# The last mixture of experts rebuilt: weights resident, picks placed by one-hot products, a chunked end, and routing products two blocks behind

## The diff under test

- Routing, in all four mixtures: the product with b2 for block t - 2 is issued after the transpose of block t, not the one for block t right behind its own transpose. In route3 the transposed weights sit in a ring of four blocks, the normed x is added in the eviction, and the small weights load during layer norm 7.
- Weights: w2 of all 16 experts starts to load in layer norm 7, w1 of 6 experts in routing, of the other 10 in the sort. w1 lies over x, xn and xT; x and xn are written to HBM before.
- Sort: the table is built on chip. DVE makes one-hot rows and one-hot tiles in five groups of ten picks per partition, and 50 bf16 products add them up in PSUM; nothing is scattered or read back.
- Loop: fully written out, expert numbers read four at a time, index columns used in place. DVE copies the expert's w1 (128 x 1024 f32) to one of two buffers. Gathers have six buffers; stores follow four tiles behind.
- End: weighing and norm in five chunks of five blocks, with x reloaded from HBM and a store for each chunk. Rows in HBM are ordered so that one partition's 25 rows lie together.

```diff
@@ expert_weights, TensorE
-                for t in range(NB):
+                for t in range(NB + 2):
                     if t >= 2:
                         pe.wait_ge(emptied, t - 1)
-                    pe.transpose(S.ps[0:n, 2 + t % 2, 0:P], comb[:, t, :], S.ident[0:P, 0:P]).then_inc(turned, 1)
-                    if b2 is not None:
-                        pe.wait_ge(emptied, t + 1)
-                        if t >= 4:
-                            pe.wait_ge(added, t - 3)
-                        pe.matmul(S.ps[0:P, 4 + t % 4, 0:D], comb_t[0:n, t * P:(t + 1) * P], b2_s[:],
+                    if t < NB:
+                        pe.transpose(S.ps[0:n, 2 + t % 2, 0:P], comb[:, t, :], S.ident[0:P, 0:P]).then_inc(turned, 1)
+                    u = t - 2
+                    if b2 is not None and u >= 0:
+                        if u >= 4:
+                            pe.wait_ge(added, u - 3)
+                        pe.matmul(S.ps[0:P, 4 + u % 4, 0:D], comb_t[0:n, (u % ring) * P:(u % ring + 1) * P], b2_s[:],
                                   start=True, stop=True).then_inc(biased, 1)
@@ sort_picks, GpSimd
-                for c in range(PC):
-                    pool.indirect_dma_start(
-                        out=S.picks, out_offset=bass.IndirectOffsetOnAxis(ap=addr[:, c:c + 1], axis=0),
-                        in_=flat[:, c:c + 1], in_offset=None).then_inc(written, 16)
@@ sort_picks, TensorE
+                for g in range(PC // C):
+                    pe.wait_ge(placed, g + 1)
+                    for c in range(C):
+                        ins = pe.matmul(S.ps[:, 5, 0:2 * T], at_row[:, g % 2, c, :],
+                                        at_tile[:, g % 2, c].rearrange("p a t -> p (a t)"),
+                                        start=g + c == 0, stop=g * C + c == PC - 1)
+                    ins.then_inc(taken, 1)
@@ sort_picks, VectorE
+                for g in range(PC // C):
+                    cols = slice(g * C, (g + 1) * C)
+                    if g >= 2:
+                        dve.wait_ge(taken, g - 1)
+                    ch.step(dve.tensor_tensor(at_tile[:, g % 2, :, 0, :], bc_mid(iota_t[0:P], C), bc(hi[:, cols], T),
+                                              ALU.is_equal))
+                    ch.step(dve.tensor_tensor(at_row[:, g % 2], bc_mid(S.iota[0:P, :], C), bc(pos[:, cols], 128),
+                                              ALU.is_equal))
+                    ch.sync()
+                    ch.link(dve.tensor_tensor(at_tile[:, g % 2, :, 1, :], at_tile[:, g % 2, :, 0, :],
+                                              bc(col[:, cols], T), ALU.mult))
+                    ch.link(dve.tensor_scalar(at_tile[:, g % 2, :, 0, :], at_tile[:, g % 2, :, 0, :], part[:], None,
+                                              ALU.mult))
+                    dve.sem_inc(placed, 1)
@@ picked_experts, GpSimd (RR, LAG = 6, 4)
+                for n in range(T + LAG):
+                    if n < T:
+                        if n >= RR:
+                            pool.wait_ge(turned, n - RR + 1)
+                        pool.indirect_dma_start(
+                            out=rows[:, n % RR, :], out_offset=None, in_=S.rows_b,
+                            in_offset=bass.IndirectOffsetOnAxis(ap=node_of[:, n:n + 1], axis=0))\
+                            .then_inc(gathered[n % RR], 16)
+                    m = n - LAG
+                    if m >= 0:
+                        pool.wait_ge(evacuated, m + 1)
+                        pool.indirect_dma_start(
+                            out=S.choices, out_offset=bass.IndirectOffsetOnAxis(ap=pick_of[:, m:m + 1], axis=0),
+                            in_=y[:, m % U, :], in_offset=None).then_inc(stored[m % U], 16)
@@ picked_experts, TensorE: per step n transposes of tile n, product 1 of n - 1, product 2 of n - 2, as before
@@ picked_experts, VectorE
+                dve.wait_ge(w1_in, 32)
+                for n in range(T + 2):
+                    if n < T:
+                        if n % U == 0:
+                            chosen = experts_of(dve, n)
+                        if n >= 2:
+                            dve.wait_ge(first, n - 1)
+                        dve.tensor_copy(aside[:, n % 2], w1[:, bass.ds(chosen[n % U], 1)].rearrange(
+                            "p a k f -> p (a k) f")).then_inc(set_aside, 1)
...
@@ weigh_and_norm, SyncE (CHUNKS = 5, C = 5)
+                for c in range(CHUNKS):
+                    sp.dma_start(z[:, blocks(c)], choices[:, blocks(c)]).then_inc(z_in[c], 16)
+                for c in range(CHUNKS):
+                    sp.wait_ge(ended, c + 1)
+                    sp.dma_start(rows_out[:, blocks(c), :], S.x[:, blocks(c), :]).then_inc(stored, 16)
```

More of the change, by code:

```diff
@@ L1165, in expert_weights @@
         n_loads = 1 + (bias is not None) + (b2 is not None)
+        if early:
+            loaded = early_in
         per_bank = 512 // n
@@ L1170, in _ @@
             def _(sp):
-                sp.dma_start(w[:], weights.rearrange("(k p) e -> p k e", p=128)).then_inc(loaded, 16)
-                if bias is not None:
-                    sp.dma_start(b_row[:], row(bias)).then_inc(loaded, 16)
-                if b2 is not None:
-                    sp.dma_start(b2_s[:], b2).then_inc(loaded, 16)
+                if not early:
+                    sp.dma_start(w[:], weights.rearrange("(k p) e -> p k e", p=128)).then_inc(loaded, 16)
+                    if bias is not None:
+                        sp.dma_start(b_row[:], row(bias)).then_inc(loaded, 16)
+                    if b2 is not None:
+                        sp.dma_start(b2_s[:], b2).then_inc(loaded, 16)
+                if on_sync:
+                    on_sync(sp)
                 if edges:
@@ L1213, in _ @@
                     act.wait_ge(turned, t + 1)
-                    act.copy(comb_t[0:n, t * P:(t + 1) * P], S.ps[0:n, 2 + t % 2, 0:P]).then_inc(emptied, 1)
+                    if t >= ring:
+                        act.wait_ge(biased, t - ring + 1)
+                    r = t % ring
+                    act.copy(comb_t[0:n, r * P:(r + 1) * P], S.ps[0:n, 2 + t % 2, 0:P]).then_inc(emptied, 1)
             @block.vector
@@ L2668, in sort_picks @@
         cum, pos = sb("cum", [P, NE3, PC]), sb("pos", [P, PC])
[L2669 to L2674, removed]
+        hi_i, hi = sb("hi_i", [P, PC], I32), sb("hi", [P, PC])
+        part, col, pad = sb("part", [P, 1]), sb("col", [P, PC]), sb("pad", [128, T])
+        number, none, half_i, half = sb("number", [128, T]), sb("none", [128, T]), sb("half_i", [128, T], I32), sb("half", [128, T])
+        consts, dve_step, counted, ranks, placed, taken, numbered = (
+            sem(x) for x in ("consts", "dve_step", "counted", "ranks", "placed", "taken", "numbered"))
         with nc.Block() as block:
@@ L2677, in _ @@
             def _(sp):
[L2678 to L2685, removed]
+                begin(sp)
             @block.gpsimd
@@ L2780, in picked_experts @@
[L2780 to L2788, removed]
+        rows = sb("rows", [128, RR, D])
@@ new lines, in picked_experts, with experts_of @@
+        hid, bias = sb("hid", [128, 2, KF, 128]), sb("bias", [128, U, KF])
+        gathered, stored = [sem(f"gathered{u}") for u in range(RR)], [sem(f"stored{u}") for u in range(U)]
+        turned, turned_out, set_aside, bias_in, first, hidden, second, evacuated = (
+            sem(x) for x in ("turned", "turned_out", "set_aside", "bias_in", "first", "hidden", "second",
+                             "evacuated"))
+        def experts_of(eng, n):
+            _, values = nc.values_load_multi_w_load_instructions(
+                expert_of[0:1, n:n + U], engines=[eng.engine], min_val=0, max_val=NE3 - 1,
@@ L2789, in expert, with _ @@
                 skip_runtime_bounds_check_because="the sort of the picks counts the starts of experts 1 to NE3 - 1 "
                                                   "that lie at or below the tile")
-            return e
-        def run(eng, *stages):
-            pipeline(eng, *stages, groups=PICK_TILES)
+            return values
+        with nc.Block() as block:
+            @block.gpsimd
+            def _(pool):
+                pool.wait_ge(rows_out, 16)
+                for n in range(T + LAG):
[12 more added lines that the diff above has]
+                            in_=y[:, m % U, :], in_offset=None).then_inc(stored[m % U], 16)
+                for u in range(U):
+                    pool.wait_ge(stored[u], T // U * 16)
+            @block.tensor
+            def _(pe):
+                chosen = {}
+                pe.wait_ge(w2_in, 16)
+                for n in range(T + 2):
+                    if n % U == 1 and n < T:
+                        chosen[n // U] = experts_of(pe, n - 1)
+                    if n < T:
+                        pe.wait_ge(gathered[n % RR], (n // RR + 1) * 16)
+                        if n >= 2:
+                            pe.wait_ge(turned_out, n - 1)
```

(137 more changed lines are left out.)

244 lines of the change are left out of this document (99 added, 145 removed).

## The program it belongs to

```python
x = x + _L3_ffn_ref(_layernorm(x, axis=-1)[None], gate_w, gate_b, w1, b1, w2, b2, gamma, beta)[0]
# _L3_ffn_ref, in words, on t = layernorm(x):
#   logits = t @ gate_w + gate_b                       16 experts, the best 2 taken
#   pair   = softmax of the two best logits
#   f      = sum of pair[j] * (relu(t @ w1[e_j] + b1[e_j]) @ w2[e_j] + b2[e_j])     w1: 256x512, w2: 512x256
#   result = layernorm(t + f) * gamma + beta
```

## The kernel as it stood

| | |
|---|---|
| time, median of 3 | 7966.09 us |
| profiled execution: its time / its span | 7955.46 us / 7953.7 us |
| PE, DVE, ACT, POOL busy, share of the span | 67%, 51%, 29%, 45% |
| PE, DVE, ACT, POOL busy, us | 5350.1, 4084.3, 2345.2, 3544.8 |
| mean granted TensorE clock | 0.805 of full speed |
| read from and written to HBM | 483.04 MB, 141.49 MB |
| layer norm 7 begins | 7145.1 us |
| the loop's first gather / last scatter | 7362.1 us / 7797.3 us |

### Profiler output for the unedited kernel

One profiled execution on the slowest core, in us unless ns is written; L12 is line 12 of the kernel. 1 busy time (PEld: TensorE's weight loads), 2 busy tenths in 40 slices (PEclk: granted clock), 3 DMA queues, 4 the chain that ended last, 5 costly groups with the idle time before them and its releaser, 6 DMA issues. The chain is left out here.

```text
span 7953.7 us, 87747 instructions
## 1 busy us (share of the span) xinstructions
PE 5350.1 (67%) x22602; PEld 3800.8 (48%) x22603; DVE 4084.3 (51%) x11595; ACT 2345.2 (29%) x4603; POOL 3544.8 (45%) x3280
## 2 busy tenths in 40 slices
PE   2876677777469767787985777389945645653771
PEld 1544456656246544454543555356534434432661
DVE  9102688888832477744566777811244444452003
ACT  1222444444112233311114555423212212210220
POOL 4767777777530177700004555000047727733330
PEclk9998777777669889997996777689977777665885
DMA  1443443333220466600002223000023323322431
GB/s 53 119 108 95 119 113 109 110 111 109 59 87 25 54 182 187 179 15 5 11 7 81 73 72 73 6 12 12 8 84 101 103 54 101 103 45 59 131 122 66
DMA packets 412706, 628.69 MB, mean 79 GB/s; under 512 B 160612, under 2 KB 281543, under 8 KB 412426
## 3 DMA queue, kind: packets, MB, share of 16 engines
q0 software_dynamic: 176192, 350.67, 17.2%
q1 hardware_dynamic: 236234, 275.07, 11.5%
HBM read 483.04 MB, written 141.49 MB: 79 GB/s over the span
## 5 line engine op out<-in xcount | busy, mean ns | idle before, releaser
L748 POOL DMA_INDIRECT conv_rows<-rows_b,end_dst x832 | 819.1, 985 | 1251.0 <-SPq L2502 998.1
L780 DVE TENSOR_TENSOR acc<-acc,ps 125x257 f32 (+1 forms) x1664 | 702.3, 422 | 740.0 <-PE ps L2548 571.5
L2548 PE MATMUL ps<-conv_rows,conv_weight_of 128*125 128x256 f32 x1664 | 622.9, 554 | 534.5 <-DMA conv_rows<-rows_b,end_dst 366.1
L2548 PEld LDWEIGHTS ps<-conv_rows,conv_weight_of 128*125 128x125 f32 x1664 | 470.0, 290 | 687.5 <-issue 421.1
L748 POOL DMA_INDIRECT hyp_rows<-rows,end_dst x416 | 412.6, 992 | 831.0 <-SPq L2012 491.5
L311 POOL DMA_INDIRECT records_src<-by_src_edge_stage,by_src_edge_slot x400 | 556.7, 1392 | 502.1 <-DMA by_src_edge_stage<-edge_rows 383.5
L475 POOL DMA_INDIRECT records_dst<-front_back,front_dst_addr x400 | 502.6, 1256 | 268.2 <-issue 268.2
L748 POOL DMA_INDIRECT gat_rows<-rows,end_dst x416 | 503.3, 1210 | 218.7 <-issue 113.4
L1374 PE MATMUL ps<-xT,experts_w 128*128 128x500 f32 (+1 forms) x1344 | 546.9, 544 | 56.7 <-DMA experts_w<-in_L_ffn_w 33.0
L748 POOL DMA_INDIRECT mpnn_rows<-rows_b,end_src x416 | 457.1, 1099 | 278.1 <-POOLq L1566 151.7
L1528 ACT ACTIVATE experts_hid<-ps,experts_consts 128x500 f32<-128x500 f32 (+1 forms) x448 | 302.4, 678 | 935.3 <-PE ps L1374 828.5
(11 more groups left out here) (559 smaller groups left out, 10551.9 us busy)
## 6 DMA issues: line engine op xcount, KB each, us to landing
mpnn_edge<-records_src SPq DMA_DIRECT2D x104, 512.0 KB, 4.0
edge_rows<-front_edge_ring SPq DMA_DIRECT2D x100, 503.9 KB
by_src_edge_stage<-edge_rows SPq DMA_DIRECT2D x100, 503.9 KB
xT<-in_L_ffn_w SPq DMA_DIRECT2D x68, 512.0 KB
conv_rows<-rows_b,end_dst POOLq DMA_INDIRECT x832, 2.8
front_attr<-in_edge_attr SPq DMA_DIRECT2D x100, 125.0 KB
rows_b<-acc SPq DMA_DIRECT2D x3, 3125.0 KB
second_w<-in_L_ffn_w SPq DMA_DIRECT2D x1, 8192.0 KB
```

Source lines behind the costliest of these rows:

```text
L748: pool.indirect_dma_start(out=rows[:, n % U, t, :], out_offset=None, in_=table, in_offset=bass.IndirectOffsetOnAxis(ap=ends[:, n * G + t:n ...
L780: dve.tensor_tensor(here, here, S.ps[0:P, t % banks, 0:width], ALU.add).then_inc(added, 1)
L2548: pe.matmul(S.ps[0:P, t, 0:D], weight_of[:, q.slot, t, :], rows[:, q.slot, t, :], start=True, stop=True).then_inc(summed, 1)
```

## Expected

Stages with barriers add up, and gathers bound the last mixture's loop; savings of 155 (loop), 63 (sort), 58 (end), 60 (routing) and 3 (small weights), 339 us off 7966, gave 7627, forecast 7630 us, 8 in 10 between 7565 and 7710.

## Measured

Run time went down by 3.8%.

The changed kernel takes 7665.16 us (median of 8 runs, 7656.16 to 7667.86) against 7965.37 us of the kernel before in the same series: a ratio of 0.9624, 95% interval 0.9612 to 0.9635, 300 us less. That is 35 us more than the 7630 us forecast, and inside the range of 7565 to 7710.

A forecast was written before the change was run, and what follows sets the result against it.

The forecast's parts named there:

- The loop: Loop over the 68 tiles no longer waits for gathers: 3.8 to 4.0 us a tile, some 275 us; 155 us saved.
- The danger named: Loop: DVE's w1 copies and GpSimd's descriptor writing stall each other, half clock; 11 us a tile, kernel 8010 us; slower: 0.03.
- The sort: Sort before the loop: 89 us of waiting for the scattered table go, one-hot operations add about 21; 63 us saved.
- Small weights loaded early: Before the last routing: loading the small routing weights early was to give 3 us.
- The end: From last scatter to end: 156 us become about 98, the store mostly hides, DVE's 70 us stay; 58 us saved.
- Routing two blocks behind: Four routings: blocks 1.86 us apart become about 1.25, set by TensorE's work at half clock; 15 us each, 60 us.

## Review

### Why the prediction was right, and where it was too good

The kernel was predicted 339 us faster (4.3%) and became 300 us faster (7965.4 to 7665.2 us, 3.8%). The main cause is the loop over the tiles, which became 174 us shorter because TensorE no longer waits for gathered rows. The direction, this cause and the range held. Of the five terms two were too small (loop and sort, by 26 us together), two too large (end and routing, by 32) and one had the wrong sign (the small weights, by 30); that the total came within 35 us owes something to errors that offset each other.

**The loop, 155 us predicted, 174 measured. This is the main cause of the result.** The prediction said that the loop over 68 tiles was bound by its row gathers, and that with six row buffers and w1 resident one tile would follow the other in 3.8 to 4.0 us, some 275 us in all. (From 436 us that leaves 161, not the 155 of its sum.) It was 3.74 us a tile, 261.5 us in all against 435.2. The wait was named rightly, but not what removes it. What held it was GpSimd's order of work, not latency alone: with stores three tiles behind the gathers each gather stood behind the store of a product that had ended only one tile before the gathered rows were needed, and copies of index columns with a wait each added about 1 us before every gather and every store. Putting back the lag of three alone made the loop 320.2 us and the kernel 7726.5 us; putting back the copies too made the loop 440.9 us and the kernel 7859.6 us, with all weights still resident. These two undo 179 us of the loop, all that it had gained, and 194 of the kernel's 300 us. So what the prediction credited, six buffers and resident weights, gives next to nothing by itself: the lag of four and the index columns used in place, which the change also has and the prediction did not name, made its term come true. No run changed the number of buffers alone; by the order of the program four would do, as tile n - 4 has been turned before the store that stands ahead of gather n is let through. The strongest other reading, that the gain came from keeping w1 on chip, is out: with w1 loaded from HBM for each tile but gathers ahead, the loop took 266.5 us and the kernel 7678.8 us.

The prediction summed TensorE's waits (116 us inside the loop) and a pace at full clock. The gain beyond the waits is 56 us less busy time for the same 1768 instructions, most of it by the clock: 0.86 granted in the loop before, 0.98 after. With the lag of three alone TensorE was busy 269 us at 0.99, so some 12 us come with the waits themselves.

**The danger named, half true.** The prediction's strongest way to be slower was DVE copies and GpSimd's descriptor writing holding each other up at half clock. A store's time on GpSimd did grow, from 1.02 to 1.22 us in the mean, and with w1 read from HBM and no DVE copies it was 1.00 us again, so the copies do hold GpSimd up, by some 0.2 us a tile. But GpSimd, busy about 2.2 us of the 3.74 us a tile, had room for it, and the clock rose. The price put on this danger was also off: at 11 us a tile the prediction's own sum gives some 8110 us, not 8010, and about 9 us a tile would have been enough to lose everything. The w1 copy itself took 0.69 us, where some 1.4 us had been allowed for (2 us a tile less the two other operations, 0.42 and 0.20).

**The sort, 63 us predicted, 70 measured.** From routing's last eviction to the first gather 112.9 us became 42.8. The five groups of one-hot operations took 3.75 us each, 18.7 us in all, where 21 had been estimated. No run took the sort apart; this is read from the two profiles.

**Small weights loaded early, 3 us gain predicted, 27 us lost. This is the step that failed.** The prediction took an early issue for an early arrival. The small routing weights were issued at 7127.5 to 7130.6 us, together with the write of x to HBM (3.2 MB) and ahead of w2 (8.4 MB), and TensorE began the logits of the last routing at 7179.2 after a wait of 30.6 us; in the kernel before TensorE began 2.3 us after the last of them was issued. With the write of x moved behind layer norm 7 that wait was 1.1 us and the kernel took 7635.5 us; from the start of layer norm 7 to the first eviction of routing it then took 56.1 us, 3.3 less than in the kernel before, which is the 3 us that had been predicted. And with the write of x left in its place and w2 held back they landed some 25 us after issue, as that write ended, and the kernel took 7650.9 us.

The Trainium skill, page DMA: Bandwidth & Descriptors, section Why a DMA increments its semaphore by 16 and not by 1, says that a transfer issued from SP or ACT runs on the largest number of engines up to 16 that divides the slowest dimension of both its sides. By that rule 125 partitions give 5 of the 16 engines, a share of 0.31, and the runs agree: 110 to 154 GB/s at a busy share of about 0.3, and 0.9 once cut into 112 and 13. The Trainium skill's same page, section Queues, rings and completion order, says that a DMA engine's increment of a semaphore lands only after every earlier write of that engine, across its queues; no run here shows that by itself. So whether the small weights waited in a queue or for the order of their increments no run here tells, nor how the further 18 us between the end of x's write (7161.0) and the logits (7179.2) divide between w2 and the write of the normed x.

**The end, 58 us predicted, 43 measured.** The prediction let DVE's 70 us set the pace, with 28 us around them, and the stores hide. DVE's work did take its 68 us, with 5.4 us of waits for x between. What was too small is the time around it: 26.1 us from the last scatter until the first chunk was there (18.8 us from its issue) and 13.4 us behind DVE's last operation, of which SP waited 10.6 for the last store; 39.5 us in all. Loads and stores of 12.8 MB (five loads of 1.9 MB and five stores of 0.64 MB) at 110 to 133 GB/s need about 98 us, so they ran nearly the whole stage of 113 us. Cut into 112 and 13 partitions they left a stage of 97.7 us.

**Routing two blocks behind, 60 us predicted, 43 measured by its own stretches.** The prediction said that blocks come 1.86 us apart because of a chain of transpose, copy and product, and that with the product two blocks behind TensorE's own work sets the pace. The chain was undone as forecast; what was too low was that work at 1.2 GHz (granted clock 0.50), 1.25 us assumed and 1.45 measured, back to back: 0.30 for the transpose and 1.15 until the next one. The trace of the kernel before already had 1.14 us from the start of a product to the next transpose. So each of the four routings gave 10 to 11 us (44.7 to 33.6 us between first and last eviction in the last). In the two profiles only 17.6 of the first three routings' 32 us show before layer norm 7, as identical code there varies by up to 25 us between runs. No run put the old order back.

By its terms: -174 loop, -70 sort, -43 routing, -43 end, +27 small weights, 303 us less in all, against 339 predicted.

### What to carry to other kernels

On an engine that takes its work in order, look at what stands ahead of a prefetch, not at how many buffers it has: a gather queued behind a store is only as early as the product that the store waits for. A small load issued early need not be early: here an 8.4 MB load queued behind it did it no harm, but a 3.2 MB write started beside it did. Give big writes a later place, or check in the trace when the small load lands. Before counting on a DMA rate, look at the busy share: a single transfer that leaves it at 0.3, as those over 125 partitions do here, is spread over few of the 16 engines.

### What the runs showed of the hardware that had not been expected

- Transfers over 125 partitions moved 110 to 154 GB/s at a DMA busy share of about 0.3; the 128-partition load of w2 with a write beside it reached 310 to 400 GB/s at 0.9 and more.
- Cut into 112 and 13 partitions, the loads of the end ran at a share of 0.9 but at 204 to 261 GB/s, for each unit of share about 0.6 of the uncut transfers (130 GB/s at 0.32).
- Three loads of 8 to 16 KB took some 25 us to land beside a 3.2 MB write, and some 50 us with an 8.4 MB load as well; about 3 us alone in the kernel before (7166.8 to 7170.0 us).
- Sixteen 128-column f32 instructions took 1.95 us in a loop without waits and 3.62 us, at a granted clock of 0.50, after a 3.7 us wait. After a wait of 3.1 us in the kernel before and of 3.2 us in the same run they took 1.95 us again. Waits of 0.4 to 0.8 us on nearly every tile left the granted clock at 0.99.
- A DVE copy of 128 x 1024 f32 from SBUF to SBUF took 0.69 us, while one of 128 x 256 f32 from PSUM took 0.42.
- An indirect store took GpSimd 1.22 us in the mean in the loop with a DVE copy of 128 x 1024 f32 for each tile, and 1.00 us without the copies.
- In the loop with a lag of three TensorE began with gathered rows about 2.8 us after the start of the gather of 128 x 256 f32.
